# Multiplying each block by its gate directly behind its bias add, in the last phase of a recurrent layer on eight cores

## The chip, the cores and the metric

The kernel runs on one Trainium2 chip, on all 8 cores, with one launch. Cores 2b and 2b+1 both compute sequence b of the four, and the result of the even one is kept. The time is device microseconds of the slowest core. Each core has the engines PE (matmul and transpose), DVE and ACT (elementwise), POOL and SP (here they issue DMAs).

## The reference

For each of four sequences of 8192 tokens of width 1024, with `xn` the normalised input:

```python
def reference(L0_attn_x, L0_attn_A, L0_attn_W_B, L0_attn_b_B, L0_attn_W_C, L0_attn_b_C, L0_ffn_w1, L0_ffn_b1, L0_ffn_w2, L0_ffn_b2):
    ...
        def step(h, bx_t):
            h = jnp.tanh(A * h + bx_t)
            return (h, h)
    ...
    xn = _layernorm(x, axis=-1)
    s = _L0_attn_ref(xn, L0_attn_A, L0_attn_W_B, L0_attn_b_B, L0_attn_W_C, L0_attn_b_C)
    g = _silu(_L0_ffn_ref(xn, L0_ffn_w1, L0_ffn_b1, L0_ffn_w2, L0_ffn_b2))
    x = x + s * g
    return x
```

`s` is the recurrence over the tokens, with a projection by `W_B` ahead of it and one by `W_C` plus `b_C` behind it. `g` is the output of a two-layer network with binarized weights, through a silu.

## The kernel before, in words

The program has three phases, with a barrier between them in which every engine waits for all (`s_ph`, the helper `bw`).

Phase 0 loads and binarizes the weights. Phase 1 is the recurrence: for 8192 steps DVE (lines 576 and 583) and ACT (line 721) hand an 8-column state to each other, while the matmuls of the network, the layer norm and the loads run beside it. It leaves the states in the DRAM tensor `hs_d` and the gate g in `g_d`, both in 16 tiles of 512 tokens.

Phase 2, from line 605 on DVE and line 786 on PE, is the one at issue. It runs over 16 tiles `t`. A tile has 1024 output features in 8 groups `ec` of 128 (partitions) by 512 tokens (columns, `TT`). In each tile:

- PE makes group `ec` with 8 matmuls (line 796) into one of four PSUM banks, `pb[0]`, `pb[1]`, `pb[4]`, `pb[5]` in turn. Before group number `g` (counted through all tiles) it waits for `s_wce` to be g - 3, that is, for the bias add four groups back.
- DVE adds the bias `bC` to each group (line 611), from PSUM into `sst_v`, and counts it on `s_wce`.
- DVE multiplies the group by g (line 619), from `sst_v` and `gb_v` into `sgst_v`, and counts it on `s_sg`. Ahead of the eight multiplications stands a wait for all eight adds. The first also waits for g's load (`s_gl`).
- PE transposes the product back, in four rounds `s4` of 8 transposes (line 810), each into `pb[2]` and `pb[3]`. The first waits for all eight multiplications of the tile. Each round also waits for the two combining adds of the round before (`s_cmb`).
- DVE adds the input x (lines 631 and 636) into `ost_v`, and POOL stores it as y.

The order of the loads is written out by hand in two queues, all of which go through the helper `dma` (line 130 issues). In it each DMA waits until the one before it on the same semaphore has landed.

- SP: per tile, the states `hs_d` (1 MB), then four pieces of x (512 KB each).
- POOL: per tile, g (2 MB), then the four stores of y (512 KB each), each of which waits for its combining adds. So the load of g of tile t stands behind the last store of tile t - 1.

The engines work in order. All large buffers are views of one tensor `arena`, so that is their name in the rows. `gb_v`, `sst_v` and `sgst_v` have two buffers each, by the tile's parity.

Of the kernel before, what the change touches and what calls it, by code (L numbers as in the profile page):

```python
# [16 lines left out]
DC = D // 128  # L17
# [6 lines left out]
def build_nc(S):  # L24
# [23 lines left out]
    with ExitStack() as ctx:  # L48
# [71 lines left out]
        SM = sems  # L120
# [375 lines left out]
        def _(vector):  # L496
# [50 lines left out]
            for w in range(NT):  # L547
# [23 lines left out]
                for j in range(TT):  # L571
                    t = w * TT + j
# [33 lines left out]
            for t in range(NT):  # L606
                p = t % 2
                if t >= 1:
                    vector.wait_ge(SM["s_wce"], DC * (t - 1))
                for ec in range(DC):  # L610
                    i = vector.tensor_scalar_add(  # L611
                        out=sst_v[p][:, TT * ec:TT * (ec + 1)],
                        in0=pb[(0, 1, 4, 5)[ec % 4]].ap()[:, :],
                        scalar1=bC_sb.ap()[:, ec:ec + 1])
                    i._wait_ge(SM["s_wcm"], DC * t + ec + 1)
                    i.then_inc(SM["s_wce"], 1)
                vector.wait_ge(SM["s_wce"], DC * (t + 1))
                for ec in range(DC):
                    i = vector.tensor_tensor(  # L619
                        out=sgst_v[p][:, TT * ec:TT * (ec + 1)],  # L620
                        in0=sst_v[p][:, TT * ec:TT * (ec + 1)],
                        in1=gb_v[p][:, TT * ec:TT * (ec + 1)], op=ALU.mult)
                    if ec == 0:
                        i._wait_ge(SM["s_gl"], 16 * (t + 1))
                    i.then_inc(SM["s_sg"], 1)
                for s4 in range(4):
                    u = 4 * t + s4
                    vector.wait_ge(SM["s_xr"], 16 * (u + 1))
                    if t >= 1:
                        vector.wait_ge(SM["s_yst"], 16 * (4 * (t - 1) + s4 + 1))  # L630
                    i = vector.tensor_tensor(
                        out=ost_v[s4][:, 0:512], in0=pb[2].ap()[:, :],
                        in1=xr_v[s4][:, 0:512], op=ALU.add)
                    i._wait_ge(SM["s_tr2"], u + 1)
                    i.then_inc(SM["s_cmb"], 1)
                    i = vector.tensor_tensor(
                        out=ost_v[s4][:, 512:1024], in0=pb[3].ap()[:, :],
                        in1=xr_v[s4][:, 512:1024], op=ALU.add)
                    i._wait_ge(SM["s_xr"], 16 * (u + 1))
                    i.then_inc(SM["s_cmb"], 1)  # L640

        @blk.scalar
        def _(scalar):
# [14 lines left out]
            for g in range(min(4, NG)):  # L658
                for _, fn in sorted(ln_compute_se(scalar, g), key=lambda x: x[0]):
                    fn()  # L660
# [195 lines left out]
```

## Time and profile before

| what | us |
|---|---|
| median of 2 runs | 6611.64 |
| lowest and highest | 6609.05, 6614.23 |
| the profiled execution, its own time | 6624.13 |
| its span, core 7 (slowest) | 6622.3 |
| spans of the eight cores | 6572.5 to 6622.3 |
| mean granted clock, core 7 | 0.712 |

The span runs from a core's first to its last instruction; the own time is that of the whole execution. Over the span of core 7, PE is busy for 47%, DVE for 52%, ACT for 34%. These shares are means over all phases: phase 2 is the last 9% of the span, and ACT does nothing in it. "PE pb L810 waited for DVE arena L619" in a row means that the instruction of line 810 on PE, which writes `pb`, started when the one of line 619 had released it. PEld is PE's weight load.

### The profile page before, as it was taken

Reading aid. Unit: us, or ns where it says so; the run is one execution under the profiler, and the core shown is the slowest. Engines: PE = TensorE matmul, PEld = TensorE weight load, DVE = VectorE, ACT = ScalarE, POOL = GpSimd, SP = SyncE. Lnnn points to the kernel's source line nnn. Section 1 sums busy time; section 2 is a strip of 40 time slices with the busy share of each in tenths; the row PEclk is TensorE's granted clock in tenths of the full one; section 3 lists DMA queues with packets and bytes.
Section 4 is the critical chain, followed back from the end, with each engine's and each line's share of the span. In section 5 each row is a group of like instructions: output and inputs, shape, how many; then the busy total and the mean of one; then the engine's idle time right before and its main releaser. Section 6 shows DMA issues by size and latency. Waiting matters only on the chain.

```text
span 6622.3 us, 55976 instructions; the slowest of 8 cores (6572.5 to 6622.3 us)
## 1 busy us (share of the span) xinstructions
PE 3132.4 (47%) x11776; PEld 1320.9 (20%) x11776; DVE 3425.2 (52%) x17933; ACT 2220.5 (34%) x9387; POOL 240.5 (4%) x450
## 2 busy tenths in 40 slices
PE   4221353535354443636353535354635455265676
PEld 4200121212111111212121212121212112122333
DVE  3445555555555555555555555555555555532444
ACT  2233333343434343434343333334333333330000
POOL 0000000000000000000000000000000000000000
PEclk7555677777777786868686767776677667686666
DMA  7510122222213131303121212221211112134555
GB/s 224 157 51 26 50 69 73 73 74 70 77 54 92 45 99 39 99 33 100 39 86 54 83 64 73 69 71 61 73 61 62 59 53 81 43 104 141 207 214 187
DMA packets 160290, 561.53 MB, mean 85 GB/s; under 512 B 20688, under 2 KB 37072, under 8 KB 153808
## 3 DMA queue, kind: packets, MB, share of 16 engines
q1 hardware_dynamic: 116496, 379.67, 18.0%
q0 software_dynamic: 43456, 178.29, 7.6%
q8 instruction: 98, 1.61, 0.1%
q14 instruction: 240, 1.97, 0.1%
HBM read 444.63 MB, written 117.44 MB: 85 GB/s over the span
## 4 chain that ended last, share of the span: by engine, by line
DVE 43%; ACT 30%; PE 11%; issue 9%; DMA 7%; DVEq 0%; POOL 0%; ACTq 0%; SPq 0%; POOLq 0%
ACT arena L721 19%; DVE pb_u L583 19%; DVE m_sc L576 18%; PE pb L371 5%; ACT arena L704 5%; PE pb L796 3%; DMA s_d<-arena 3%; PE pb L810 2%; ACT arena L677 2%; DMA arena<-s_d 2%; DVE ln_sc L197 1%; ACT arena L690 1%; DVE arena L619 1%; ACT L721 1%; ACT L268 1%
## 5 line engine op out<-in xcount | busy, mean ns | idle before, releaser
L721 ACT ACTIVATE arena<-pb_u 128x8 f32<-128x8 f32 x8192 | 1453.8, 177 | 3381.8 <-DVE pb_u L583 3380.4
L576 DVE TENSOR_TENSOR m_sc<-arena,a_sb 128x8 f32<-128x8 f32 x8191 | 1368.5, 167 | 2205.4 <-ACT arena L721 2159.5
L583 DVE TENSOR_TENSOR pb_u<-m_sc,arena 128x8 f32<-128x8 f32 x8192 | 1436.2, 175 | 279.3 <-DVE m_sc L576 0.2
L349 PE MATMUL pb<-arena 128*128 128x512 bf16 x4096 | 1038.0, 402 | 885.1 <-ACT arena L704 884.8
L371 PE MATMUL pb<-arena 128*128 128x512 bf16 x4096 | 1154.3, 452 | 574.3 <-DMA arena<-s_d 394.7
L327 PE MATMUL pb<-arena,wbt_sb 128*128 128x512 bf16 x1024 | 382.6, 545 | 728.9 <-ACT arena L677 695.2
L371 PEld LDWEIGHTS pb<-arena 128*128 128x128 bf16 x4096 | 452.8, 113 | 1277.8 <-issue 1011.8
L349 PEld LDWEIGHTS pb<-arena 128*128 128x128 bf16 x4096 | 387.5, 101 | 1533.6 <-issue 1237.5
L281 PE MATMUL pb_tr<-ident_b,arena 128*128 128x128 bf16 x512 | 59.6, 288 | 961.6 <-DVE arena L298 949.0
L704 ACT ACTIVATE arena<-pb,b_sb,al1s_sb 128x512 bf16<-128x512 f32 x512 | 395.4, 772 | 0.1
L327 PEld LDWEIGHTS pb<-arena,wbt_sb 128*128 128x128 bf16 x1024 | 122.3, 126 | 977.7 <-issue 913.5
L796 PE MATMUL pb<-arena 128*128 128x512 bf16 x1024 | 278.0, 443 | 46.1 <-DMA arena<-wct 46.1
L611 DVE TENSOR_SCALAR arena<-pb,bC_sb 128x512 f32<-128x512 f32 x128 | 96.1, 751 | 303.6 <-PE pb L796 303.6
L281 PEld LDWEIGHTS pb_tr<-ident_b,arena 128*128 128x128 bf16 x512 | 46.4, 129 | 975.7 <-issue 959.7
L810 PE MATMUL pb<-ident_f,arena 128*128 128x128 f32 x512 | 124.6, 425 | 164.3 <-DVE arena L619 93.7
L754 PE MATMUL pb<-ident_f,arena 128*128 128x128 f32 x512 | 109.5, 402 | 119.1 <-ACT arena L649 43.1
L130 POOL DMA_DIRECT2D g_d<-arena x128 | 70.4, 550 | 2355.0 <-ACT arena L690 2259.4
L796 PEld LDWEIGHTS pb<-arena 128*128 128x128 bf16 x1024 | 114.1, 111 | 204.6 <-issue 175.0
L677 ACT ACTIVATE arena<-pb,bB_sb 128x512 f32<-128x512 f32 x120 | 140.4, 1170 | 0.0
L810 PEld LDWEIGHTS pb<-ident_f,arena 128*128 128x128 f32 x512 | 100.4, 223 | 191.2 <-DVE arena L619 102.7
L130 POOL DMA_DIRECT2D xnt_d<-arena x128 | 69.5, 543 | 1660.7 <-DVE arena L298 1450.0
L754 PEld LDWEIGHTS pb<-ident_f,arena 128*128 128x128 f32 x512 | 98.2, 215 | 129.9 <-DMA arena<-w2n 50.7
(48 smaller groups left out, 1118.6 us busy)
## 6 DMA issues: line engine op xcount, KB each, us to landing
arena<-s_d SPq DMA_DIRECT2D x512, 512.0 KB, 3.4
arena<-x SPq DMA_DIRECT2D x84, 512.0 KB, 3.7
g_d<-arena POOLq DMA_DIRECT2D x128, 256.0 KB, 2.7
arena<-g_d POOLq DMA_DIRECT2D x16, 2048.0 KB, 11.0
y<-arena POOLq DMA_DIRECT2D x64, 512.0 KB, 3.2
arena<-x POOLq DMA_DIRECT2D x44, 512.0 KB, 4.5
arena<-w1n SPq DMA_DIRECT2D x32, 512.0 KB, 5.8
s_d<-arena POOLq DMA_DIRECT2D x32, 512.0 KB, 6.0
```

What stands on the lines that cost most here:

```text
L130: d = eng.dma_start(out=out, in_=in_)
L327: i = tensor.matmul(out=pb[ec % 2].ap()[:, :], lhsT=wbt_sb.ap()[:, D * dc + 128 * ec: D * dc + 128 * (ec + 1)], rhs=xnw_v[w % 3][dc], star ...
L349: i = tensor.matmul(out=pb[2 + hc % 2].ap()[:, :], lhsT=s1p_v[(16 * t + q) % 2][:, r * 1024 + dc * 128: r * 1024 + dc * 128 + 128], rhs=xn ...
L371: i = tensor.matmul(out=pb[4 + dout % 2].ap()[:, :], lhsT=s2p_v[(16 * t + q2) % 2][:, (hc % 16) * 128: (hc % 16) * 128 + 128], rhs=hst_v[: ...
L576: i1 = vector.tensor_tensor(out=m_sc.ap()[:, 8 * (t % 2):8 * (t % 2) + 8], in0=hp, in1=a_sb.ap()[:, 0:8], op=ALU.mult)
L583: i2 = vector.tensor_tensor(out=pb_u.ap()[:, 8 * usl:8 * usl + 8], in0=m_sc.ap()[:, 8 * (t % 2):8 * (t % 2) + 8], in1=bxw_v[w % 2][:, 8 * ...
L677: i = scalar.add(out=bxwr[(w + 1) % 2][:, ec, :], in_=pb[ec % 2].ap()[:, :], add=bB_sb.ap()[:, ec:ec + 1])
L704: i = scalar.activation(out=hst_v[:, TT * hc:TT * (hc + 1)], in_=pb[2 + hc % 2].ap()[:, :], func=AF.Gelu, bias=b1_sb.ap()[:, hc:hc + 1], s ...
L721: i3 = scalar.activation(out=hswin_v[:, 8 * sl:8 * sl + 8], in_=pb_u.ap()[:, 8 * usl:8 * usl + 8], func=AF.Tanh)
L754: i = tensor.transpose(out=bank.ap()[:, 128 * (b % 4):128 * (b % 4 + 1)], in_=wsc[c % 4][:, 128 * b:128 * (b + 1)], identity=ident_f.ap()[ ...
L796: i = tensor.matmul(out=pb[WB[ec % 4]].ap()[:, :], lhsT=wct_v[:, D * dc + 128 * ec: D * dc + 128 * (ec + 1)], rhs=hsb_v[p][:, TT * dc:TT * ...
L810: i = tensor.transpose(out=pb[2 + dc // 4].ap()[:, 128 * (dc % 4): 128 * ((dc % 4) + 1)], in_=sgst_v[p][:, TT * dc + 128 * s4: TT * dc + 1 ...
```

## The change

In phase 2 the loop over the eight adds and the loop over the eight multiplications become one. The wait for all adds of the tile becomes a wait, ahead of each multiplication, for the add of the same group. Nothing else is changed; the line numbers behind it are one lower (line 619 is 618, 796 is 795, 810 is 809).

```diff
--- before.py
+++ after.py
@@ -614,8 +614,7 @@
                         scalar1=bC_sb.ap()[:, ec:ec + 1])
                     i._wait_ge(SM["s_wcm"], DC * t + ec + 1)
                     i.then_inc(SM["s_wce"], 1)
-                vector.wait_ge(SM["s_wce"], DC * (t + 1))
-                for ec in range(DC):
+                    vector.wait_ge(SM["s_wce"], DC * t + ec + 1)
                     i = vector.tensor_tensor(
                         out=sgst_v[p][:, TT * ec:TT * (ec + 1)],
                         in0=sst_v[p][:, TT * ec:TT * (ec + 1)],
```

DVE in the second tile of phase 2, before: line 611 is the bias add, 619 the multiplication, 631 the first combining add.

```order
L611 TENSOR_SCALAR arena<-pb,bC_sb 128x512 [waits s_wce,s_wcm]
L611 TENSOR_SCALAR arena<-pb,bC_sb 128x512 [waits s_wcm] x7
L619 TENSOR_TENSOR arena<-arena 128x512 [waits s_wce,s_gl]
L619 TENSOR_TENSOR arena<-arena 128x512 x7
L631 TENSOR_TENSOR arena<-pb,arena 128x512 [waits s_xr,s_yst,s_tr2]
```

The same place now (618 is the multiplication); the third pair is shown by its add, and five more pairs, which read alike, follow ahead of the first combining add.

```order
L611 TENSOR_SCALAR arena<-pb,bC_sb 128x512 [waits s_wce,s_wcm]
L618 TENSOR_TENSOR arena<-arena 128x512 [waits s_wce,s_gl]
L611 TENSOR_SCALAR arena<-pb,bC_sb 128x512 [waits s_wcm]
L618 TENSOR_TENSOR arena<-arena 128x512 [waits s_wce]
L611 TENSOR_SCALAR arena<-pb,bC_sb 128x512 [waits s_wcm]
```

The wait for g (`s_gl`) stood behind all eight adds of the tile and now stands behind the first; seven adds are queued behind it.

The other end of that wait is on POOL, whose order is the same before and now: a load of g, four stores of y, the next load of g.

```order
L130 DMA arena<-g_d 128x4096 [waits s_sg,s_gl]
L130 DMA y<-arena 128x1024 [waits s_cmb,s_yst] x4
L130 DMA arena<-g_d 128x4096 [waits s_sg,s_gl]
```

Nothing moved here: the load of g is still issued once the last store of the tile before is.

## Rows read from the trace of the kernel before

**Rows 1.** The spans of the cores, with the mean granted clock.
```profile
core 0: 6591.5 us, clock 0.723
core 6: 6610.6 us, clock 0.712
core 7: 6622.3 us, clock 0.712
```

**Rows 2.** Timeline of core 7, tile 0 (start, us, engine, line), and its g landing.
```profile
6044.63 0.54 POOL L130 DMA_DIRECT2D arena<-g_d  x1
...
DMA to landing us min/median/max: 9.4/9.4/9.4
...
6051.54 0.75 DVE L611 TENSOR_SCALAR arena<-pb,bC_sb 128x512 f32<-128x512 f32 x1 [135.71 <-PE pb L796]
...
6064.16 0.75 DVE L611 TENSOR_SCALAR arena<-pb,bC_sb 128x512 f32<-128x512 f32 x1 [0.97 <-PE pb L796]
6065.01 4.91 DVE L619 TENSOR_TENSOR arena<-arena 128x512 f32<-128x512 f32 x8
```

**Rows 3.** Timeline of core 7, last combining adds and g's issues, tiles 0, 11, 14, 15.
```profile
6082.82 0.68 DVE L636 TENSOR_TENSOR arena<-pb,arena 128x512 f32<-128x512 f32 x1
6084.84 0.53 POOL L130 DMA_DIRECT2D arena<-g_d  x1
...
6471.53 0.68 DVE L636 TENSOR_TENSOR arena<-pb,arena 128x512 f32<-128x512 f32 x1
6476.47 0.53 POOL L130 DMA_DIRECT2D arena<-g_d  x1 [0.94 <-issue]
...
6576.71 0.68 DVE L636 TENSOR_TENSOR arena<-pb,arena 128x512 f32<-128x512 f32 x1
6578.74 0.53 POOL L130 DMA_DIRECT2D arena<-g_d  x1
...
6612.41 0.68 DVE L636 TENSOR_TENSOR arena<-pb,arena 128x512 f32<-128x512 f32 x1
```

**Rows 4.** Core 0: timeline, then who waited for g's 15 loads, and their landings.
```profile
6075.63 0.68 DVE L636 TENSOR_TENSOR arena<-pb,arena 128x512 f32<-128x512 f32 x1
6077.53 0.54 POOL L130 DMA_DIRECT2D arena<-g_d  x1
...
6241.58 0.68 DVE L636 TENSOR_TENSOR arena<-pb,arena 128x512 f32<-128x512 f32 x1
6249.67 0.54 POOL L130 DMA_DIRECT2D arena<-g_d  x1
...
6260.59 0.69 DVE L619 TENSOR_TENSOR arena<-arena 128x512 f32<-128x512 f32 x1 [3.96 <-DMA arena<-g_d]
...
6581.57 0.68 DVE L636 TENSOR_TENSOR arena<-pb,arena 128x512 f32<-128x512 f32 x1
...
  DVE arena L619: 8.2, 5
...
DMA to landing us min/median/max: 10.0/11.4/13.1
```

**Rows 5.** Timeline of core 7, tile 4.
```profile
6188.55 18.46 PE L796 MATMUL pb<-arena 128*128 128x512 bf16 x64
...
6192.16 0.53 POOL L130 DMA_DIRECT2D arena<-g_d  x1
6192.21 0.75 DVE L611 TENSOR_SCALAR arena<-pb,bC_sb 128x512 f32<-128x512 f32 x1 [2.12 <-PE pb L796]
...
6204.95 0.75 DVE L611 TENSOR_SCALAR arena<-pb,bC_sb 128x512 f32<-128x512 f32 x1 [1.35 <-PE pb L796]
...
6207.05 0.75 DVE L611 TENSOR_SCALAR arena<-pb,bC_sb 128x512 f32<-128x512 f32 x1 [1.35 <-PE pb L796]
6207.91 4.91 DVE L619 TENSOR_TENSOR arena<-arena 128x512 f32<-128x512 f32 x8
...
6212.87 1.97 PE L810 MATMUL pb<-ident_f,arena 128*128 128x128 f32 x8 [5.86 <-DVE arena L619]
...
6225.10 0.69 DVE L631 TENSOR_TENSOR arena<-pb,arena 128x512 f32<-128x512 f32 x1 [2.12 <-PE pb L810]
6225.71 0.68 DVE L636 TENSOR_TENSOR arena<-pb,arena 128x512 f32<-128x512 f32 x1
```

**Rows 6.** Core 7: g's landings, that of tile 4, and of tiles 1 to 15.
```profile
DMA to landing us min/median/max: 11.3/11.3/11.3
...
DMA to landing us min/median/max: 10.4/11.0/12.8
```

**Rows 7.** Stretches of tile 4 (busy PE, PEld, DVE, ACT, POOL; granted clock; DMA share; GB/s).
```profile
6188.50:6192.20 3.70, 3.70 (x11) 1.36 (x9) 1.29 (x2) 0.00 (x0) 0.56 (x2) 0.50 0.36 144
6192.20:6206.00 13.80, 13.80 (x53) 5.66 (x52) 5.26 (x7) 0.00 (x0) 0.49 (x1) 0.81 0.73 267
```

## The prediction

> **What bounds the kernel now.** Four readings, in this order. First the spans: core 7 is the slowest with 6622.3 us, core 0 is 30 us shorter [rows 1]. The end is set by the slowest core, so both are followed. The change touches only the last phase, which on core 7 fills the last 578 us or so: tile 0's first evacuation starts at 6051.54 [rows 2], and the last combining add ends at 6612.41 + 0.68 = 6613.09 [rows 3]. From the first tile's last add (6082.82 + 0.68 = 6083.50, rows 3) to there are 15 tiles in 529.6 us: a period of **35.3 us**. On core 0 it is (6582.25 - 6076.31) / 15 = **33.7 us** [rows 4].
>
> Second, one tile on the timeline of core 7 [rows 5]. PE runs 64 matmuls (8 groups of 8) from 6188.55 for 18.46 us. DVE adds the bias to group 0 at 6192.21 and then one group each 2.10 us, idle between, until the eighth add at 6207.05. At 6207.91 come the eight multiplications by g in one block of 4.91 us, and PE stands for 5.86 us until they end. Then come four rounds of transposes and adds, to 6226.39. So of the multiplications the whole block lies on the path: add 7's start to transposes, 5.82 us. This is what the edit wants to hide.
>
> Third, where g comes from. POOL issues g's load behind the four y stores of the tile before, at 6192.16 [rows 5], and it lands 11.3 us later, at 6203.5 [rows 6]. Over the 15 tiles of core 7 the median is 11.0, from 10.4 to 12.8. Today that is hidden, since the first multiplication comes only at 6207.9; on core 7 no DVE wait is put down to g. Core 0 shows how little room there is: in one tile all eight adds are done, DVE then stands 3.96 us, and the first multiplication starts at 6260.59, which is the load's issue at 6249.67 plus 10.9; five tiles there lose 8.2 us so [rows 4]. That is the resource that ends last once the multiplications want to start early.
>
> Fourth, the granted clock: 0.50 (1.2 GHz) in the tile's first group, after the transposes with their gaps, 0.81 in the groups behind it [rows 7]. This gives the 3.7 us of the first group and 2.10 us of the others.
>
> **The change, part by part.** No instruction is added to the arithmetic: 128 adds and 128 multiplications as before. Each multiplication now waits for its own add, and the multiplication of group 0, which also waits for g, moves from behind eight adds to behind one.
>
> *Cost of the pairs.* An add followed by a multiplication that waits for it: start to start 6207.91 - 6207.05 = 0.86 us [rows 5]. A multiplication followed by an add that does not wait on it is not in the trace; bounded below by the spacing inside the block, (4.91 - 0.69) / 7 = 0.60, and above by a multiplication that has to end first, 0.69. I take 0.61, the spacing of the two combining adds (6225.71 - 6225.10), which read PSUM like the bias add does. So 1.47 us a pair, at most 1.55. Below PE's 2.10 us a group: with g at hand, the pairs would hide behind PE.
>
> In the Trainium skill, page "VectorE: DVE Perf Modes", section "The DRAIN you can't avoid", a semaphore after each operation is said to cost nothing extra. This trace differs: 0.86 us from an add to the multiplication that waits for it, 0.60 between multiplications that don't wait. By the page a pair would be about 1.21 us.
>
> *What the new wait holds up.* DVE works in order. Behind multiplication 0 stand adds 1 to 7, and PE may run only four groups ahead of the adds (its group 5 waits for add 1). In the tile of rows 5: add 0 at 6192.21, multiplication 0 would be ready at 6193.1, but g lands at 6203.5. PE finishes groups 1 to 4 by 6192.2 + 8.4 = 6200.6 and stands. At 6203.5 DVE begins: multiplication 0, then seven pairs, the last multiplication ending at 6203.5 + 7 x 1.47 + 0.69 = g + **10.98**. PE's last three groups fit beside this: group 5 starts at g + 1.4, and even if it runs at the 0.50 clock (3.4 us) and the next two at 2.10, group 7 is done at g + 9.0, while its add is due at g + 0.61 + 6 x 1.47 = g + 9.4. So the end of the multiplications is at 6214.5, where it was 6207.91 + 4.91 = 6212.8: **1.7 us later, not 4 earlier**. Breaking even needs g to land within 6212.8 - 11.0 - 6192.2 = 9.6 us of add 0; it took 11.3.
>
> *The new period.* The chain becomes: last combining add, g's issue, landing, 10.98, then 0.06 to the transposes and 13.52 for the four rounds (6212.87 to 6226.39). Nothing of PE's matmuls is in it. From last add to g's issue: in the first tile 6084.84 - 6083.50 = 1.3, in the last 6578.74 - 6577.39 = 1.35, at worst 6476.47 - 6472.21 = 4.3, the mean of the 15 is 2.2, since a store waits for the one before it [rows 3]. Core 7: 2.2 + 11.0 + 11.0 + 13.6 = **37.8 us against 35.3**, +2.5. Core 0: the issue takes 1.2 in its first tile, 7.4 in its worst (6242.26 to 6249.67), 2.65 in the mean; 2.65 + 11.4 + 11.0 + 13.6 = **38.6 against 33.7**, +4.9 [rows 4].
>
> *Tile 0* alone gains: its g was issued early and lands at 6044.63 + 9.4 = 6054.0, just behind add 0 [rows 2]. There the add of group 7 (6064.16) is followed by one multiplication: end at 6064.16 + 0.86 + 0.69 = 6065.7 in place of 6065.01 + 4.91 = 6069.9, so -4.2.
>
> *Sum.* Core 7: 15 x 2.5 - 4.2 = +33, span 6655. Core 0: 15 x 4.9 - 4.2 = +69, span 6661. So the slowest core goes from 6622.3 to about 6661, **+38 us**, and it may well be another core than before, as the cores draw together once a DMA and DVE set their pace. The profiled execution took 6624.1 us and the median of the runs is 6611.6; the difference of two kernels should carry over: 6611.6 + 38 = **6650 us**, 0.6% slower.
>
> **The rivals.**
> *B, the overlap works* (the other side). If g is there when multiplication 0 wants it, every tile gains what tile 0 gains: 16 x 4.2 = 67, giving 6545. Its place is g's landing, its point of decision 9.6 us after add 0 (at 2.10 us a group). For it: tile 0. Against it: the shortest of 15 landings is 10.4 and the issue comes about when add 0 does. It would need the profiled loads to be well slower than others.
>
> *C, PE becomes cold and stays so.* PE now stands about 4 us in each tile, after which its last three groups might all run at the 0.50 level that rows 7 show after the gaps of the transposes. Then group 7 is done at g + 1.4 + 3 x 3.4 = g + 11.6, its pair ends 1.55 later at g + 13.2: 2.2 us more a tile, 15 x 2.2 = +33 on top, 6683. Against it: a group after the transposes recovers within one group. The Trainium skill, page "TensorE: Matmul & The Clock Gate", section "Why this matters for your kernels", warns against idle gaps of PE between matmul bursts for this reason; the trace agrees that the clock is low after them (0.50).
>
> *D, the pairs are cheap.* If an add and its multiplication run at block spacing, 1.21 a pair, the seven pairs save 7 x 0.26 = 1.8 a tile, 15 x 1.8 = 27: +11, 6623. It is the time by the rule on the semaphore cited above. Against it: the 0.86 of rows 5.
>
> *E, no change*: the stage is masked by a transfer that is on the path anyway, 6612. For it: five tiles of core 0 wait for g already. Against it: eleven multiplication blocks of core 0's sixteen and all of core 7's start right behind their add.
>
> **How the numbers follow.** The forecast 0.72, C 0.10, D 0.08, B 0.05, E 0.05. The unknown bounds: issue at its shortest in each tile (1.3 instead of 2.2 to 2.65) and landing at 10.4 take 15 x (1.35 + 1.0) = 35 from core 0 and 15 x (0.9 + 0.6) = 22 from core 7, leaving +3 at the slowest core; I do not believe both at once and end the range at +10, or 6622, which takes in D. Above, 1.55 a pair adds 15 x 7 x 0.08 = 8, and C ends at 6683. Range 6622 to 6685. Two per cent, about what a measurement of this kernel can tell from no change, is 132 us: no case reaches it, the largest is C's 71. Faster by over 2% 0.01, within 2% 0.97, slower by over 2% 0.02.
>
> **What would show it.** In the changed kernel's profile, the first multiplication of each tile but tile 0 must be put down to g's landing, with DVE idle some 8 to 11 us ahead of it; PE must stand about 4 us behind its fifth group; the last multiplication must end 11 us behind g; the period must be near 38 us on all cores. The transposes' wait on the multiplications shrinks from 5.9 us, which alone is no gain. The forecast is wrong if g lands within 9 us of add 0, if the period falls below 35 us (B), if the pairs are spaced 1.2 us (D), or if groups 6 and 7 still take 3.4 us (C).

## The result, and the profile after

The changed kernel takes 6644.64 us (median of 11 runs, 6634.72 to 6667.3) against 6610.08 (10 runs). The ratio of the means is **1.0064, 95% interval 1.0048 to 1.0081**: slower by 0.6%, 42 us of 6610 (the medians differ by 35), and within 2%. The forecast was 6650 in a range of 6622 to 6685.

The spans of its profiled execution:

```profile
core 0: 6632.1 us, clock 0.719
...
core 4: 6655.0 us, clock 0.722
...
core 6: 6613.1 us, clock 0.727
core 7: 6635.5 us, clock 0.723
```

The slowest core is 33 us above that of before [rows 1], and it is another one: 4, not 7. Core 0 grew by 41 us, core 7 by 13 and core 4 by 65 (its span was 6590.2 before).

Now who waited for whom from tile 1 on, on core 4 (us in total, times, longest):

```profile
DVE arena L618 <- DMA arena<-g_d: 174.8, 15, 13.3
...
PE pb L795 <- DVE arena L611: 105.5, 15, 8.7
...
PE pb L809 <- DVE arena L618: 31.3, 15, 2.8
```

The first row was not there at all on core 7 before, and was 8.2 us in 5 times on core 0 [rows 4]. Now the multiplications wait for g in each of the 15 tiles, 11.7 us each (10.5 to 11.9 in the mean of each core). The second row is what follows from it: PE stands 7.0 us a tile for the bias adds that are queued behind the waiting multiplication. The third is the wait that the edit was to shorten: it fell from 5.86 us a tile [rows 5] to 2.1, and the time rose. A wait that shrinks says nothing of the path if another one opened ahead of it.

The same tile as in [rows 5], number 4, on core 4's timeline:

```profile
6192.45 10.53 PE L795 MATMUL pb<-arena 128*128 128x512 bf16 x40
...
6195.11 0.54 POOL L130 DMA_DIRECT2D arena<-g_d  x1
6196.11 0.75 DVE L611 TENSOR_SCALAR arena<-pb,bC_sb 128x512 f32<-128x512 f32 x1 [2.13 <-PE pb L795]
6208.12 0.69 DVE L618 TENSOR_TENSOR arena<-arena 128x512 f32<-128x512 f32 x1 [11.26 <-DMA arena<-g_d]
6208.73 0.74 DVE L611 TENSOR_SCALAR arena<-pb,bC_sb 128x512 f32<-128x512 f32 x1
6209.58 0.69 DVE L618 TENSOR_TENSOR arena<-arena 128x512 f32<-128x512 f32 x1
6209.63 7.00 PE L795 MATMUL pb<-arena 128*128 128x512 bf16 x24 [6.64 <-DVE arena L611]
6210.19 0.75 DVE L611 TENSOR_SCALAR arena<-pb,bC_sb 128x512 f32<-128x512 f32 x1
...
6218.69 0.69 DVE L618 TENSOR_TENSOR arena<-arena 128x512 f32<-128x512 f32 x1
6219.44 1.62 PE L809 MATMUL pb<-ident_f,arena 128*128 128x128 f32 x8 [2.81 <-DVE arena L618]
```

g is issued at 6195.11 and lands 13.0 us later. Add 0 is done at 6196.9, then DVE stands for 11.26 us. PE goes on through 40 matmuls, five groups, to 6203.0; its next group needs the bank that add 1 has to free, and it stands too, for 6.64 us. Its clock in that stretch (busy PE, PEld, DVE, ACT, POOL; granted clock; DMA share; GB/s):

```profile
6196.10:6206.30 10.20, 6.88 (x32) 2.94 (x30) 0.75 (x1) 0.00 (x0) 0.00 (x0) 0.99 0.92 324
```

From 6208.12 the pairs run 1.46 us apart (6208.73 to 6210.19), the last multiplication ends at 6219.38, 11.3 us behind g. PE needs its remaining 24 matmuls only 7.00 us and is done at 6216.6, ahead of the last add.

The landings of g, tiles 1 to 15 of core 4, next to 10.4/11.0/12.8 in [rows 6]:

```profile
L130 POOL DMA_DIRECT2D arena<-g_d x15: 532/535/535, 6081.0 to 6609.9; - x15
...
DMA to landing us min/median/max: 10.2/12.3/14.1
```

The two lines are of different cores. On core 4 itself the median was 11.5 before; over the eight cores the mean landing went from 11.6 to 11.8 us. So it is hardly the landing that grew, but what waits for it.

And the period, from the end of tile 0 to the end of tile 15 (to be held against [rows 3, 4]):

```profile
6079.23 0.68 DVE L635 TENSOR_TENSOR arena<-pb,arena 128x512 f32<-128x512 f32 x1
...
6645.07 0.68 DVE L635 TENSOR_TENSOR arena<-pb,arena 128x512 f32<-128x512 f32 x1
```

(6645.75 - 6079.91) / 15 = 37.7 us on core 4. It was 33.35 there before. Worked out in the same way from the timelines, the period is 37.0 to 38.0 on all eight cores, where it was 33.3 to 33.7 on cores 0 to 5 and 35.0 and 35.3 on 6 and 7.

### The profile page after: what moved, and what is told of

The parts are those of the page before. It is cut to its first block, busy times and chain, and to the rows that moved or that the text cites. A ratio compares the mean times of both kernels' runs of the same rounds, so it can differ in the third digit from the quotient of the medians.

```text
span 6655.0 us, 56088 instructions; the slowest of 8 cores (6613.1 to 6655.0 us)
## 1 busy us (share of the span) xinstructions
PE 3079.8 (46%) x11776; PEld 1301.0 (20%) x11776; DVE 3427.0 (51%) x17933; ACT 2226.1 (33%) x9387; POOL 241.3 (4%) x450
## 3 DMA queue, kind: packets, MB, share of 16 engines
q14 instruction: 241, 1.97, 0.1%
## 4 chain that ended last, share of the span: by engine, by line
DVE 42%; ACT 29%; DMA 10%; PE 9%; issue 9%; POOL 0%; DVEq 0%; ACTq 0%; POOLq 0%; SPq 0%
ACT arena L720 19%; DVE pb_u L583 18%; DVE m_sc L576 18%; PE pb L371 7%; ACT arena L703 5%; DMA arena<-g_d 3%; DMA s_d<-arena 3%; DMA arena<-s_d 2%; ACT arena L676 2%; PE pb L809 2%; DVE arena L618 1%; DVE ln_sc L197 1%; ACT arena L689 1%; DVE arena L611 1%; ACT L720 1%
## 5 line engine op out<-in xcount | busy, mean ns | idle before, releaser
L349 PE MATMUL pb<-arena 128*128 128x512 bf16 x4096 | 1011.7, 394 | 918.9 <-ACT arena L703 915.1
L371 PE MATMUL pb<-arena 128*128 128x512 bf16 x4096 | 1142.1, 448 | 578.3 <-DMA arena<-s_d 398.5
L795 PE MATMUL pb<-arena 128*128 128x512 bf16 x1024 | 275.9, 437 | 151.2 <-DVE arena L611 105.5
L618 DVE TENSOR_TENSOR arena<-arena 128x512 f32<-128x512 f32 x128 | 88.7, 693 | 189.6 <-DMA arena<-g_d 177.6
L753 PEld LDWEIGHTS pb<-ident_f,arena 128*128 128x128 f32 x512 | 98.2, 215 | 131.6 <-DMA arena<-w2n 52.8
```

The lines of the kernel that those rows point to most:

```text
L349: i = tensor.matmul(out=pb[2 + hc % 2].ap()[:, :], lhsT=s1p_v[(16 * t + q) % 2][:, r * 1024 + dc * 128: r * 1024 + dc * 128 + 128], rhs=xn ...
L371: i = tensor.matmul(out=pb[4 + dout % 2].ap()[:, :], lhsT=s2p_v[(16 * t + q2) % 2][:, (hc % 16) * 128: (hc % 16) * 128 + 128], rhs=hst_v[: ...
L753: i = tensor.transpose(out=bank.ap()[:, 128 * (b % 4):128 * (b % 4 + 1)], in_=wsc[c % 4][:, 128 * b:128 * (b + 1)], identity=ident_f.ap()[ ...
L795: i = tensor.matmul(out=pb[WB[ec % 4]].ap()[:, :], lhsT=wct_v[:, D * dc + 128 * ec: D * dc + 128 * (ec + 1)], rhs=hsb_v[p][:, TT * dc:TT * ...
```

## The experiments

All ratios are against the kernel before, run on the same chip. Runs e1 to e4 were made on one chip and e5 to e7 on another, on which that kernel took 6588.8 and 6606.2 us, so the ratios are compared and not the times. 0.001 is 6.6 us. Theory A is the prediction's: g's landing holds the adds that are queued behind the first multiplication. Rival P, new with the first expectation, says that the interleaving itself costs. "..." marks lines of a diff that are left out.

### The load of g issued a tile earlier, with the change (e1)

```diff
-                dma(gpsimd, "s_gl", gb_v[t % 2], g_d[t, :, :],
-                    waits=[("s_sg", DC * (t - 1) if t >= 2 else 0)])
+                for tg in ((0, 1) if t == 0 else (t + 1,)):
+                    if tg < NT:
+                        dma(gpsimd, "s_gl", gb_v[tg % 2], g_d[tg, :, :],
+                            waits=[("s_sg", DC * (tg - 1) if tg >= 2 else 0)])
```

> The changed kernel with g's load issued one tile earlier: ahead of the four y stores of its tile POOL now issues the load for the next one, as gb_v's second buffer allows. Theory A (g's landing holds the adds behind the first multiplication): the wait on g is gone, the last multiplication ends 1.55 us behind the start of the last add, and each tile gains what tile 0 gained, 4.2 us against the kernel before. Period 31 us where it was 35.3 and 29 to 29.5 on the cores that had 33.4; about 67 us below before, near 6545, ratio 0.990. Rival P (the interleaving itself costs, by its eight waits of DVE on its own semaphore): the time stays above before, 6620 to 6645. Rival C (PE goes cold after standing): like A here, since PE no longer stands, so it isn't told apart by this run.

Measured: **0.9894** [0.9862, 0.9925], 70 us below before and 112 below the changed kernel. So the same interleaving that cost 42 us gives 70 once g is there. One tile on its slowest core, 6:

```profile
6193.92 0.75 DVE L613 TENSOR_SCALAR arena<-pb,bC_sb 128x512 f32<-128x512 f32 x1 [2.87 <-PE pb L797]
6194.78 0.69 DVE L620 TENSOR_TENSOR arena<-arena 128x512 f32<-128x512 f32 x1
6195.73 0.75 DVE L613 TENSOR_SCALAR arena<-pb,bC_sb 128x512 f32<-128x512 f32 x1 [0.26 <-PE pb L797]
...
6206.09 0.75 DVE L613 TENSOR_SCALAR arena<-pb,bC_sb 128x512 f32<-128x512 f32 x1 [0.18 <-PE pb L797]
6206.95 0.69 DVE L620 TENSOR_TENSOR arena<-arena 128x512 f32<-128x512 f32 x1
6207.70 1.09 PE L811 MATMUL pb<-ident_f,arena 128*128 128x128 f32 x8 [1.64 <-DVE arena L620]
```

Each pair fits between two groups of PE, and 1.55 us lie between the last add's start and the last multiplication's end (6206.09 to 6207.64), as the prediction's tile 0 had it. The waits of DVE on its own semaphore are the same as in the changed kernel, so they are not the cost: rival P falls. The period came to 28.4 to 29.3 us, under the 29 to 31 expected; 4.9 us a tile below the kernel before on cores 0 to 5, where 4.2 was priced. Taken apart in the mean of these cores, the stretch from the last add to the last multiplication is 4.4 us shorter, the rounds of transposes are 1.8 us shorter (the last section), and 1.1 us are lost again between the end of a tile and the next add 0. There PE meets a wait that the kernel before doesn't have, for the states:

```profile
PE pb L797 <- DMA arena<-hs_d: 15.1, 7, 3.6
```

That is core 6; on each of the cores it is 7 to 10 tiles and 11 to 15 us in total, so it takes most of the 1.1. That DMA lands in 8.5 us (median) on core 6, where it took 5.8 on core 7 before.

### The same load, without the change (e2)

The same edit in the kernel before.

> The kernel before with the same earlier load of g. Theory A: almost nothing on the slowest core, since the block of multiplications came 3.4 us behind g's landing there; the cores on which the profile has waits on g (mean 1.1 us a tile behind the landing) gain at most 1 us a tile. 6595 to 6612, ratio 0.998 to 1.000. If moving the load helps by itself (less contention with x), the time would be 20 us or more lower, and run e1's gain would not be the interleaving's.

Measured: **0.9991** [0.9964, 1.0018], as theory A expected. The period is 33.3 on every core, where it was 33.3 to 33.7 on cores 0 to 5 and 35.0 and 35.3 on the two whose groups of PE ran slower. The early load alone gives nothing that can be told from no change; of e1's gain, the part that is not the interleaving's is at most this 0.001 and its interval.

### The loads as before, the multiplications later (e3)

```diff
-                for ec in range(DC):
+                for kind, ec in [("a", 0), ("a", 1), ("a", 2), ("a", 3), ("a", 4), ("a", 5),
+                                 ("m", 0), ("m", 1), ("m", 2), ("a", 6), ("m", 3), ("m", 4),
+                                 ("m", 5), ("a", 7), ("m", 6), ("m", 7)]:
...
-                vector.wait_ge(SM["s_wce"], DC * (t + 1))
-                for ec in range(DC):
+                    vector.wait_ge(SM["s_wce"], DC * t + ec + 1)
```

> The loads as in the kernel before, the same waits as in the changed kernel (each multiplication waits for its own add), but the order on DVE is six adds, multiplications 0 to 2, add 6, multiplications 3 to 5, add 7, multiplications 6 and 7. So the wait on g stands behind six adds, 10.5 us or less behind add 0, when PE can go on through its eight groups. Theory A: last multiplication 6.5 to 7 us behind g's landing in place of 11.0; period near 33.5 on every core, time 6590 to 6605, 40 to 50 us below the changed kernel and 5 to 20 below before. Rival P: seven more waits on its own semaphore than before, as in the changed kernel, so the time stays within 15 us of the changed kernel's 6645.

Measured: **0.9982** [0.9964, 1.0000], 54 us below the changed kernel, a little more than the 40 to 50 expected. The 12 us below before can't be told from no change. A tile of its slowest core, 5:

```profile
6159.85 0.75 DVE L614 TENSOR_SCALAR arena<-pb,bC_sb 128x512 f32<-128x512 f32 x1 [0.98 <-PE pb L799]
6162.35 1.90 DVE L622 TENSOR_TENSOR arena<-arena 128x512 f32<-128x512 f32 x3 [1.75 <-DMA arena<-g_d]
6164.16 0.74 DVE L614 TENSOR_SCALAR arena<-pb,bC_sb 128x512 f32<-128x512 f32 x1
6164.82 1.88 DVE L622 TENSOR_TENSOR arena<-arena 128x512 f32<-128x512 f32 x3
6166.62 0.74 DVE L614 TENSOR_SCALAR arena<-pb,bC_sb 128x512 f32<-128x512 f32 x1
6167.29 1.28 DVE L622 TENSOR_TENSOR arena<-arena 128x512 f32<-128x512 f32 x2
```

g's landing is still what multiplication 0 waits for (at 6162.33), but only two adds stand behind the wait, and PE does not stand. The last multiplication ends 6.2 us behind g, where it was 11.0. This is a cure that touches no DMA: the wait is moved behind the work that does not need g.

### Only the first multiplication moved (e4)

```diff
-                for ec in range(DC):
+                for kind, ec in [("a", 0), ("m", 0)] + [("a", e) for e in range(1, 8)] + [
+                        ("m", e) for e in range(1, 8)]:
...
```

> The loads as in the kernel before; only multiplication 0 moves behind add 0, the other seven stay in a block behind add 7. Theory A: the whole wait on g is still ahead of adds 1 to 7. PE restarts 1.4 us behind g and needs three groups, then the block of seven: last multiplication 11.8 (groups of 1.74 us) to 12.9 us (2.10) behind g, in place of 11.0 in the changed kernel: 6655 to 6675. Rival P: most of the pairs are gone, so the time comes back to 6610 to 6620. Rival C: all three groups behind the stall at the lower clock, 3.4 us each, puts the end 16 to 17 us behind g and the time above 6700.

Measured: **1.0153** [1.0119, 1.0186]. That is 59 us above the changed kernel: one multiplication in front of seven adds costs more than all eight interleaved. Rival P is excluded once more. But the size is a miss. 1.0153 of 6611.6 is 6713 us: above theory A's 6655 to 6675, and in time where rival C was put (over 6700). The end of the multiplications fits neither: theory A had it 11.8 to 12.9 us behind g, rival C 16 to 17. Tile 5 of core 2:

```profile
6249.42 0.69 DVE L621 TENSOR_TENSOR arena<-arena 128x512 f32<-128x512 f32 x1 [10.74 <-DMA arena<-g_d]
6250.03 2.72 DVE L613 TENSOR_SCALAR arena<-pb,bC_sb 128x512 f32<-128x512 f32 x4
6250.92 7.17 PE L798 MATMUL pb<-arena 128*128 128x512 bf16 x24 [6.13 <-DVE arena L613]
...
6254.53 0.75 DVE L613 TENSOR_SCALAR arena<-pb,bC_sb 128x512 f32<-128x512 f32 x1 [1.78 <-PE pb L798]
6256.40 0.75 DVE L613 TENSOR_SCALAR arena<-pb,bC_sb 128x512 f32<-128x512 f32 x1 [1.12 <-PE pb L798]
6258.13 0.75 DVE L613 TENSOR_SCALAR arena<-pb,bC_sb 128x512 f32<-128x512 f32 x1 [0.98 <-PE pb L798]
6258.79 4.29 DVE L621 TENSOR_TENSOR arena<-arena 128x512 f32<-128x512 f32 x7
6263.15 1.97 PE L812 MATMUL pb<-ident_f,arena 128*128 128x128 f32 x8 [5.06 <-DVE arena L621]
```

After its 6.13 us of standing PE makes the first group in 3.6 us (6250.92 to the add at 6254.53) and the next two in 1.87 and 1.73. The granted clock of the two stretches:

```profile
6250.20:6253.70 3.50, 2.78 (x7) 1.02 (x8) 2.55 (x4) 0.00 (x0) 0.00 (x0) 0.50 0.42 150
6253.80:6257.60 3.80, 3.80 (x17) 1.67 (x16) 1.50 (x2) 0.00 (x0) 0.00 (x0) 0.89 0.79 293
```

So rival C's mechanism is real: standing brings PE down to 1.2 GHz (0.50). But it lasts for one group and not for three. The end of the multiplications is 13.9 us behind g in the mean of core 2's 15 tiles. In the changed kernel the same cold group is there (0.51 from 6209.6 to 6213.1 on core 4) and hidden, since the adds come only 1.46 us apart and the last of them is due later than PE is done; here nothing hides it. With the transposes, which take 13.6 us here and 12.9 there, that makes (13.9 - 11.0) + 0.7 = 3.6 us a tile, 15 x 3.6 = 54 of the 59 us. The rest is about what tile 0 accounts for: here it keeps its block of seven and doesn't gain, 30.9 us from its first add to its end on core 2, where core 4 of the changed kernel took 27.1. The interval of the ratio alone is wider than this remainder.

### g one place earlier (e5)

```diff
-                dma(gpsimd, "s_gl", gb_v[t % 2], g_d[t, :, :],
-                    waits=[("s_sg", DC * (t - 1) if t >= 2 else 0)])
+                if t == 0:
+                    dma(gpsimd, "s_gl", gb_v[0], g_d[0, :, :])
...
+                    if s4 == 3 and t + 1 < NT:
+                        dma(gpsimd, "s_gl", gb_v[(t + 1) % 2], g_d[t + 1, :, :],
+                            waits=[("s_sg", DC * t)])
```

> The changed kernel with g's load issued one place earlier on POOL, ahead of the last y store of the tile before instead of behind it. Theory A says that the period is the chain combining add, issue, landing, 11 us, so it falls by as much as the issue moves, 3.4 to 4 us a tile (one store), until g lands about when PE would have finished anyway: period from 37.4 to about 33.7, time 50 to 58 us below the changed kernel, ratio to before 0.997 to 1.001. If the interleaving rather than g's time were the cost, a move of one place would change the time by little (less than 15 us).

Measured: **0.9971** [0.9954, 0.9987], 61 us below the changed kernel. g's issue moved from 1.4 to 2.4 us behind the last combining add to 1.6 to 2.2 ahead of it, 3.5 us in the mean of the cores, and the period went to 33.4 to 34.2, 3.6 us less. DVE still waits for g in every tile of its slowest core, 3:

```profile
  DVE arena L621: 115.3, 15
...
DMA to landing us min/median/max: 10.9/11.8/12.6
```

7.7 us each, and the kernel is nonetheless no slower than before. g lands 7.5 to 8.4 us behind the start of add 0 in the mean of each core, where it was 11.3 to 12.6 in the changed kernel. Where the point of decision lies depends on PE's pace. Before, add 0 to the last multiplication took 18.0 to 18.5 us on cores 0 to 5, with groups of 1.73 us; less the 11.0 behind g that leaves about 7 us. The prediction's 9.6 is that of a tile with groups of 2.10 us. So this run lies a little beyond the point for the quick groups: the same stretch takes 18.5 to 19.4 us on its eight cores. Shorter transposes (12.9 to 13.4 us for 13.6) and the gain in tile 0 go the other way and are of the same size.

### The loads of x held until g has landed (e6)

```diff
                         waits=[("s_cmb", 8 * t if (t >= 1 and s4 == 0) else 0),
+                               ("s_gl", 16 * (t + 1)
+                                if (t >= 1 and s4 == 0) else 0)])
```

> The changed kernel with the four x loads of a tile held on SP until g has landed. Is g's landing of 11 to 12.6 us the cost of its own 2 MB, or of the x loads (512 KB each, about 4 us each) that run beside it? If x shares the 16 engines with it, g lands in 7 to 8 us and the period falls by about 4 to 33.5, ratio to before about 0.997; x's last piece then lands some 24 us behind the last add, still ahead of its combining add. If g's own transfer sets the time, landing stays above 10.5 and the ratio at 1.006 or worse.

Measured: **1.0066** [1.0041, 1.0091], nothing gained. Yet neither answer fits whole. The landings of g, core 0:

```profile
DMA to landing us min/median/max: 7.8/9.7/10.7
```

On the eight cores the mean landing is 9.0 to 10.1 us, so x did cost g some 2 us. But x now runs beside the y stores, and g stands behind them in POOL's queue:

```profile
6249.77 0.53 POOL L130 DMA_DIRECT2D y<-arena  x1 [6.05 <-DMA y<-arena]
6252.94 0.53 POOL L130 DMA_DIRECT2D y<-arena  x1 [2.63 <-DVE arena L637]
6256.12 0.53 POOL L130 DMA_DIRECT2D y<-arena  x1 [2.65 <-DMA y<-arena]
6256.64 0.53 POOL L130 DMA_DIRECT2D arena<-g_d  x1
```

One store waits 6.05 us for the one before, and the issue of g comes 4.2 us behind the last add on core 0, where it was 2.4 in the changed kernel; over the cores it is 3.8 to 5.0 for 1.4 to 2.4. The 2 us that landing gained, the issue gave back, and the period stayed at 37.3 to 38.1. Which share of the remaining 9.7 us is g's own transfer alone was not measured.

### Early g, and transposes in two pairs of banks (e7)

The load of g as in e1; the combining adds read the same banks, and PE's group 2 of the next tile, which writes bank 4, waits for all combining adds of the tile before.

```diff
-                    tensor.wait_ge(SM["s_cmb"], 2 * u)
+                    if s4 == 0:
+                        tensor.wait_ge(SM["s_cmb"], 2 * u)
+                    else:
+                        tensor.wait_ge(SM["s_cmb"], 2 * (u - 1))
...
-                            out=pb[2 + dc // 4].ap()[:, 128 * (dc % 4):
+                            out=pb[(2 if s4 % 2 == 0 else 4) + dc // 4].ap()[:, 128 * (dc % 4):
```

> Run e1 (g early) with the four rounds of transposes alternating between two pairs of PSUM banks (2, 3 and 4, 5, free by then), so that PE need not stand 1.47 us for the combining adds of each round. With the wait on g gone, the trace of e1 shows PE as the pace: period 28.4 to 29.3, of which 11.8 to 12.1 us for the four rounds. Three waits of up to 1.47 go: 3 to 4 us a tile, 45 to 60 us: ratio to before 0.980 to 0.982. Rival: DMA becomes the pace. A tile moves 7 MB, 285 GB/s at 24.5 us; if g, x, y and the states don't fit, the period stays above 26.5 with waits on x or on the stores, ratio above 0.984.

Measured: **0.9812** [0.9782, 0.9842], 124 us below before: the best version of this study. The ratio is in the first band, but the rival is present too. The period is 25.3 to 26.7, not 24.5, and a new wait stands on the slowest core, 1:

```profile
PE pb L799 <- DMA arena<-hs_d: 69.3, 14, 9.3
...
DVE arena L632 <- DMA arena<-x: 29.6, 10, 6.2
```

PE now waits 5.0 us a tile for the states, which SP issues behind the x loads; that DMA lands in 13.0 us (median) where it took 5.8 before. The wait was there in e1 already, smaller, though the expectation took PE for its pace. The transfers are what PE meets next.

## Why the prediction was right

- *What is late next.* Right. The waits put down to g's landing are there in 15 of 15 tiles, 11.3 us of standing in the tile shown and 10.5 to 11.9 in the mean of each core (8 to 11 forecast). e1 takes the wait on g away, e3 puts it behind six adds, e5 shortens it, and each undoes the loss; e4 keeps it ahead of seven adds and loses more.
- *10.98 us from landing to the last multiplication.* Measured in the mean of 15 tiles 10.98 to 11.05 on the eight cores; 1.46 us a pair against 1.47. The 0.61 taken from the combining adds for a multiplication followed by an add was right (6208.12 to 6208.73). So rival D, the cheap pairs, falls: from an add to the multiplication that waits for it are 0.85 to 0.86 us. The Trainium skill, page "VectorE: DVE Perf Modes", section "The DRAIN you can't avoid", has a semaphore cost nothing extra; these rows do not agree, and they decide.
- *Periods of 37.8 and 38.6.* Measured 37.2 on core 7 and 37.45 on core 0: too high by 0.6 and 1.15. On core 7 the landing term was 11.6 and not 11.0, the issue 1.7 and not 2.2, and the transposes 13.0 and not 13.6: the last one is an error of its own (below), the other two nearly cancel. (The 11.0 was the median of the landings; their mean was 11.2.) On core 0 the issue took 2.4 for 2.65, the landing 11.4 as assumed, the transposes 12.7.
- *The sum.* +38 forecast, +42 by the ratio, +33 between the profiled slowest cores. That another core would be the slowest was right; that it would be core 0 or 7 was not. Core 4 had the second longest period and the latest end of tile 0. That the sum is so close has luck in it. The forecast gave core 0 +69 and core 7 +33, and the profile shows +41 and +13. Their periods were overestimated by 17 and 9 us in 15 tiles, and their phase 2 began 8 and 10 us earlier than in the profile of before, which is no work of the edit: over the eight cores add 0 of tile 0 came between 6019 and 6053 us, before between 6031 and 6052. Core 4, the latest of them, filled the place.
- *Tile 0.* Forecast -4.2. From its first add to its last multiplication it is 3.7 to 5.2 us shorter on six cores; on cores 2 and 3, where PE's groups were slower in that tile, only 1.2 and 1.0.
- *The lower end of the range.* Its working slips. With the shortest issue and landing core 0 keeps +34 (6626) and core 7 +11 (6633), so the slowest core would be 7, +11 on 6622.3 and not +3. The end that was chosen, +10, is about that all the same.
- *PE stands about 4 us.* Wrong in size: 5.2 to 7.2 us in the mean. The step worked with groups of 2.10 us, those of core 7 at clock 0.81; at the 0.99 that core 4 was granted (row above) the four groups are done earlier, and PE stands longer for the same g. It cost nothing, since the last three groups fit in any case.
- *Rival C*: the forecast allowed for one cold group of PE behind the stall, and e4 shows that this is the right count; the rival's three were not seen. *Rival B*, the other side, is what e1 measured: 67 us priced, 70 measured, though it is made up of other terms (see e1). *Rival E*, no change, is excluded by the interval, which starts at 1.0048.

## What to carry to other kernels

When a block of waiting work is moved ahead in an engine that works in order, ask first when its own input lands, and not how long it takes: all that is queued behind it now waits for that input as well. Here the wait for a 2 MB load stood almost harmlessly behind eight adds, with 1 to 3.4 us to spare in the mean (it cost 8.2 us in all on core 0), and put behind one add it held seven others and through them PE. The cure is either to issue the load a tile earlier or to put the wait behind what does not need it; each took the loss away, and only with the load a full tile earlier did the overlap pay as hoped (70 us).

## What was not expected of the hardware

The transposes became faster. Four rounds with their adds take 13.58 to 13.59 us on every core before, and 12.7 to 13.0 in the changed kernel. Before, a round of 8 transposes takes 1.97 us behind 5.86 us of standing [rows 5]. In the changed kernel, tile 5 of core 4, PE stands only 1.64:

```profile
6258.24 1.10 PE L809 MATMUL pb<-ident_f,arena 128*128 128x128 f32 x8 [1.64 <-DVE arena L618]
6260.81 1.94 PE L809 MATMUL pb<-ident_f,arena 128*128 128x128 f32 x8 [1.47 <-DVE arena L635]
```

In e1 three rounds of the tile shown run so, in 1.09 and 1.06 us, and the fourth takes 1.94. The granted clock of these two stretches (busy PE, PEld, DVE, ACT, POOL; clock; DMA share; GB/s) is that of the upper level nearly throughout in the first and the lower in the second:

```profile
6207.70:6215.30 7.60, 3.22 (x24) 2.56 (x24) 3.86 (x6) 0.00 (x0) 0.53 (x1) 0.94 0.96 374
6215.40:6218.60 3.20, 1.87 (x8) 1.47 (x8) 1.29 (x2) 0.00 (x0) 0.00 (x0) 0.50 0.70 289
```

So a shorter wait of PE ahead of the transposes goes with 2.4 GHz in the first rounds, and a round takes 0.87 us less then. In tiles 1 to 15 of the eight cores the first round runs in under 1.2 us in 111 of 120 tiles of e1 and in 78 of the changed kernel, and in none of before and of e4, which have 5 us and more of standing there. No step had priced this. In e1 it is worth 1.8 us a tile on cores 0 to 5, of which 1.1 is lost again ahead of add 0; in the changed kernel it took some 0.6 us a tile off the loss.

Behind one to three such rounds the clock falls, with gaps of 1.47 us between them. e7 supports that it is the gaps: there they are 0, 0.60 and 0.13 us, and all 512 rounds of the eight cores take 1.04 to 1.10 us. The four rounds are over sooner there, too, so it is not shown by that alone. One tile of core 1:

```profile
6107.73 1.97 PE L816 MATMUL pb<-ident_f,arena 128*128 128x128 f32 x16 [1.64 <-DVE arena L620]
6110.29 2.26 PE L816 MATMUL pb<-ident_f,arena 128*128 128x128 f32 x16 [0.60 <-DVE arena L637]
```

Why e1 keeps the clock for up to three rounds and the changed kernel for one in tiles 1 to 15 was not tested.

The Trainium skill, page "TensorE: Matmul & The Clock Gate", section "Why this matters for your kernels", asks for no long idle gaps between bursts. The traces agree, with the 0.50 behind 5.86 us of standing (6213 to 6226 in [rows 5]'s tile) and behind 6.13, and the 0.94 behind 1.64; they also have the clock fall in rounds whose gaps are 1.47 us only.
